# A perceiver block on eight cores: ring loads issued by ScalarE, a ring of three slots, 51 resident FFN pieces

## The diff under test

ScalarE issues the ring's loads, the first three behind `x2_ready` and the others between its GELUs; SyncE issues everything else in one order without the ring. The ring has 3 slots, 51 pieces are resident, and 13 are streamed (pieces 0, 5, ... 60). The projected queries, and later x1, lie in the slot of `zT`. `LATER_BEHIND` goes: each `bc_w` piece is issued when its slot is spent.

```diff
-        RING = 4
+        RING = 3
-        R_FREE = 15
+        R_FREE = 16
-        xc, xcT, kT, qT = (slots(RES + i) for i in range(4))
+        xc, xcT, kT = (slots(RES + i) for i in range(RING))
+        qT = slots(R_ZT)
-        RING_BEHIND = R_WO + 5
-        LATER_BEHIND = {4: 1, 5: 1, 8: 1, 12: 1}
 # SyncE
-            for r in range(RING_BEHIND):
+            for r in range(R_B):
                 load_resident(r)
-            for turn in range(RING):
-                load_through_ring(turn)
-            for r in range(RING_BEHIND, R_B):
-                load_resident(r)
+            sp.wait_ge(x2_ready, 2)
             for k in range(KD):
                 sp.dma_start(gate_slot[k], gate_w[:, k]).then_inc(gate_in[k], 16)
-                if k % 2:
-                    load_through_ring(RING + k // 2)
-            r = R_B
-            for turn in range(RING + KD // 2, STREAMED):
-                while r < RES and resident[r] < through_ring[turn][1]:
-                    load_resident(r)
-                    r += 1
-                load_through_ring(turn)
-            for r in range(r, RES):
+            for r in range(R_B, RES):
                 load_resident(r)
...
-            for turn in range(STREAMED, len(through_ring)):
-                load_through_ring(turn)
-                for _ in range(LATER_BEHIND.get(turn - last_begins, 0)):
-                    load_later()
-            while later:
-                load_later()
+            for k in range(KD):
                 sp.wait_ge(used, used_to(LAST, resident[k]))
                 sp.dma_start(bc_slot[k], bc_w[:, k]).then_inc(bc_in[k], 16)
 # ScalarE
+            act.wait_ge(x2_ready, 2)
+            for turn in range(RING):
+                act.dma_start(slots(RES + turn), ffn_w[through_ring[turn][1]]).then_inc(ring_in[turn], 16)
...
+            def load_through_ring(turn):
+                if turn >= RING:
+                    act.wait_ge(used, used_to(*through_ring[turn - RING]))
+                act.dma_start(slots(RES + turn % RING), ffn_w[through_ring[turn][1]]).then_inc(ring_in[turn % RING], 16)
+
+            def reload(step, first, end):
+                for h in streamed:
+                    turn = ring_turn(step, h) + RING
+                    if first <= h < end and turn < len(through_ring):
+                        load_through_ring(turn)
+
             for step in range(STEPS):
+                heard = 0
                 for i in range(CHUNKS):
+                    reload(step, heard, (i + 1) * PER + i)
+                    heard = (i + 1) * PER + i
                     act.wait_ge(hsum_ready, CHUNKS * step + i + 1)
                     nc.scalar.activation(hidT[i], hidT[i], ACT.Gelu).then_inc(hidT_ready, 1)
+                if step < LAST:
+                    reload(step, heard, HALVES)
             act.wait_ge(used, used_to(LAST, END_H - 1))
             nc.scalar.activation(gt, ps[:, GATE * BANK:(GATE + 2) * BANK], ACT.Tanh, scale=0.5).then_inc(gt_ready, 1)
             copy(x2_copy, ps[:, X2 * BANK:(X2 + 2) * BANK]).then_inc(x2_copied, 1)
+            reload(LAST, heard, HALVES)
```

More of the change, by code:

```diff
@@ L318, in load_resident @@
                 sp.dma_start(slots(r), ffn_w[resident[r]]).then_inc(res_in[r % IN_FLIGHT], 16)
[L320 to L325, removed]
-            for r in range(RING_BEHIND):
+            for r in range(R_B):
                 load_resident(r)
-            for turn in range(RING):
-                load_through_ring(turn)
-            for r in range(RING_BEHIND, R_B):
+            sp.wait_ge(x2_ready, 2)
+            for k in range(KD):
+                sp.dma_start(gate_slot[k], gate_w[:, k]).then_inc(gate_in[k], 16)
+            for r in range(R_B, RES):
                 load_resident(r)
             for k in range(KD):
-                sp.dma_start(gate_slot[k], gate_w[:, k]).then_inc(gate_in[k], 16)
-                if k % 2:
-                    load_through_ring(RING + k // 2)
-            r = R_B
-            for turn in range(RING + KD // 2, STREAMED):
-                while r < RES and resident[r] < through_ring[turn][1]:
-                    load_resident(r)
-                    r += 1
-                load_through_ring(turn)
-            for r in range(r, RES):
-                load_resident(r)
-            later = list(range(KD))
-            def load_later():
-                k = later.pop(0)
                 sp.wait_ge(used, used_to(LAST, resident[k]))
                 sp.dma_start(bc_slot[k], bc_w[:, k]).then_inc(bc_in[k], 16)
-            last_begins = ring_turn(LAST, streamed[0])
-            for turn in range(STREAMED, len(through_ring)):
-                load_through_ring(turn)
-                for _ in range(LATER_BEHIND.get(turn - last_begins, 0)):
-                    load_later()
-            while later:
-                load_later()
             sp.wait_ge(bc_row_zero, 1)
```

## What the kernel has to compute

```python
x = x + xattn(ln(x), ctx)                 # Wq, Wk, Wv, Wout
x = x + scan(ln(x))                       # a diagonal complex recurrence, B, C, D
n = ln(x)                                 # x from here on is n's source
x_norm  = layer_norm(n) * in_gamma + in_beta
thought = x_norm[:, -1, :] @ agg_w + agg_b          # one row for each batch entry
for _ in range(4):                                  # the four FFN steps
    t = layer_norm(thought) * pn_gamma + pn_beta
    t = gelu(t @ d1_w + d1_b)                       # 1024 -> 4096
    thought = thought + (t @ d2_w + d2_b)           # 4096 -> 1024
broadcast = thought @ bc_w + bc_b
gate = sigmoid(n @ gate_w + gate_b)
x = x + layer_norm(n + gate * broadcast) * out_gamma + out_beta
```

## Baseline

| what | us |
|---|---|
| median of 3 runs | 286.15 (285.27 to 288.37) |
| the profiled execution's own time | 283.95 |
| its span, slowest core (core 7) | 282.1 |
| spans of the 8 cores | 276.0 to 282.1 |
| TensorE busy in the span | 238.7 (85%) |
| DMA in the chain that ended last | 18% of the span |

### Its profile

The page is one execution under the profiler, slowest core; times in us unless marked ns, Lnnn a source line. Parts: engine busy times, 40 slices in busy tenths (PEclk is TensorE's granted clock), DMA queues, the critical chain, the costliest instruction groups (busy, mean ns, idle before and its releaser), DMA issues.

```text
span 282.1 us, 5460 instructions; the slowest of 8 cores (276.0 to 282.1 us)
## 1 busy us (share of the span) xinstructions
PE 238.7 (85%) x2440; PEld 110.2 (39%) x2440; DVE 70.8 (25%) x230; ACT 18.4 (7%) x35; POOL 22.6 (8%) x40
## 2 busy tenths in 40 slices
PE   7699875998873967999995966899999999989980
PEld 2599833443730421232331322323552345215630
DVE  2237064005266431010010000431043104301145
ACT  1024030000300100000000000000000000002001
POOL 7000003000600101000000000010001000120000
PEclk9688896689999575999988999799999999999995
DMA  5999999999999996999999999768877787999911
GB/s 143 334 315 330 340 328 347 336 343 345 333 304 335 323 342 173 306 318 340 339 336 346 326 312 339 250 210 286 287 231 243 274 292 236 258 325 358 354 69 74
DMA packets 20982, 82.36 MB, mean 292 GB/s; under 512 B 2744, under 2 KB 2888, under 8 KB 18912
## 3 DMA queue, kind: packets, MB, share of 16 engines
q1 hardware_dynamic: 20668, 82.02, 88.2%
q10 hardware_dynamic: 292, 0.01, 0.1%
HBM read 81.50 MB, written 0.52 MB: 291 GB/s over the span
## 4 chain that ended last, share of the span: by engine, by line
PE 57%; DMA 18%; issue 10%; DVE 9%; SPq 2%; POOL 2%; DVEq 0%; POOLq 0%; ACT 0%
PE ps L963 18%; DMA mem<-in_ffn_w_dram 15%; PE ps L944 11%; PE ps L857 7%; PE ps L809 6%; PE ps L927 5%; DMA mem<-in_WkT_dram 3%; PE ps L799 2%; PE ps L902 2%; SPq L318 2%; PE ps L871 1%; PE ps L880 1%; PE ps L828 1%; POOL mem L407 1%; PE ps L776 1%
## 5 line engine op out<-in xcount | busy, mean ns | idle before, releaser
L944 PE MATMUL ps<-mem 128*4 128x256 f32 (+1 forms) x1216 | 63.0, 356 | 9.4 <-DMA mem<-in_ffn_w_dram 9.2
L963 PE MATMUL ps<-mem 128*4 128x512 f32 (+1 forms) x512 | 61.8, 610 | 4.4 <-DVE mem L683 2.9
L944 PEld LDWEIGHTS ps<-mem 128*4 128x4 f32 x1216 | 31.4, 88 | 41.3 <-DMA mem<-in_ffn_w_dram 17.3
L963 PEld LDWEIGHTS ps<-mem 128*4 128x4 f32 (+1 forms) x512 | 12.7, 89 | 46.9 <-issue 43.3
L785 PE MATMUL ps<-mem 128*128 128x256 f32 (+1 forms) x54 | 24.8, 573 | 2.4 <-POOL mem L383 1.6
L407 POOL TENSOR_TENSOR mem<-mem 128x1 f32<-128x1 f32 (+1 forms) x10 | 7.8, 785 | 221.5 <-DVE mem L658 149.4
L673 DVE STREAM_TRANSPOSE mem<-ps 128x512 f32<-128x512 f32 x8 | 5.7, 717 | 55.9 <-PE ps L963 55.9
L857 PE MATMUL ps<-mem 128*128 128x512 f32 x32 | 18.5, 752 | 0.8 <-DVE mem L608 0.8
L725 DVE SCALAR_TENSOR_TENSOR mem<-ps,mem 128x128 f32<-128x128 f32 x4 | 1.4, 338 | 69.9 <-PE ps L944 69.9
L809 PE MATMUL ps<-mem 128*128 128x128 f32 x128 | 16.5, 299 | 0.0
L809 PEld LDWEIGHTS ps<-mem 128*128 128x128 f32 x128 | 16.4, 215 | 0.0
(11 more groups left out here) (146 smaller groups left out, 135.2 us busy)
## 6 DMA issues: line engine op xcount, KB each, us to landing
mem<-in_ffn_w_dram SPq DMA_DIRECT2D x106, 512.0 KB, 13.4
mem<-in_WqT_dram SPq DMA_DIRECT2D x4, 1024.0 KB, 15.5
mem<-in_WoT_dram SPq DMA_DIRECT2D x4, 1024.0 KB, 26.7
mem<-in_agg_w_dram SPq DMA_DIRECT2D x4, 1024.0 KB, 19.8
mem<-in_gate_w_dram SPq DMA_DIRECT2D x8, 512.0 KB, 10.9
mem<-in_bc_w_dram SPq DMA_DIRECT2D x8, 512.0 KB, 8.5
mem<-in_WkT_dram SPq DMA_DIRECT2D x1, 1024.0 KB, 9.2
mem<-in_WvT_dram SPq DMA_DIRECT2D x1, 1024.0 KB, 21.2
```

The source lines that it names most:

```text
L944: last = nc.tensor.matmul(out[32 * n:32 * n + NB, :], hidT[i][:, at, :], piece_of(step, h)[:, n * W4 + cols.start:n * W4 + cols.stop], sta ...
L963: last = nc.tensor.matmul(hid_bank(step, i)[32 * j:32 * j + through, :], tT[:, k, 0:through], piece_of(step, h)[:, j % 2 * H4:(j % 2 + 1) ...
```

## Forecast, written ahead of the run

It took transfers to bound the first and last FFN steps, TensorE the middle ones. Step one ending about 2 us later and another 2 to 3 us in the last step led to 290.5 us, range 285.0 to 294.5.

## Measured

Run time went up by 3.4%.

The changed kernel takes 293.28 us (292.36 to 294.43, 6 runs), the kernel before 284.6 us over six runs. The ratio is 1.0342, 95% interval 1.0291 to 1.0393: slower by 3.4%. Some executions show one die's cores at a lower granted clock and are some per cent longer; ratios leave them out, so this one isn't the quotient of the two medians (1.0305). The profiled execution of the changed kernel took 293.06 us; its slowest core's span is 291.3 us (286.8 to 291.3 over the cores).

A forecast was written before the change was run, and what follows sets the result against it.

The forecast's parts named there:

- the early fetch: End of first step: ScalarE's ring fetches the second step's first pieces while residents are missing, taking 3.2 to 4.8 us.
- SyncE, standing still until piece 0 was used: First step: SyncE issued its next ring load only at 109.81 us, losing 2.4 us of transfers that the new order keeps.
- the reloads saved in the middle steps: Middle steps: TensorE is busy 28.2 of 28.3 us, so the three reloads saved there are worth nothing.
- two queues share evenly: Last step: with bc pieces beside the ring, a ring piece costs 3.2 us where one is wanted every 2.2 us.
- this slip in the last step: Last step: ring pieces slip 1 us each; less slack and bound, 2 to 3 us over the 1.3 us of waits before.
- the slack of the first pieces: Last step: spare time of the first ring pieces, subtracted from the slip of 1 us a piece; no size of its own.
- a bound that the step's 18 transfers set: Last step: a limit set by all 18 pieces, subtracted from the slip of 1 us a piece; no size of its own.

## Review

### Why the time came out slower, and which steps of the prediction held

The kernel became 3.4% slower (ratio 1.0342, 1.0291 to 1.0393; medians 284.6 and 293.28 us). The main cause is that loads which nobody needs yet now run on a second DMA queue beside the loads that TensorE is waiting for. In the last FFN step these are the eight pieces of `bc_w` (the bc pieces), which SyncE issues at once and which are used behind the step, and ScalarE's ring, the slots through which 13 of the 64 weight pieces are loaded anew in each step: with both queues busy the engines of core 7 gave 49.8% of their time to the bc pieces and 44.3% to the ring. One queue had moved the loads as they were issued, the bc pieces between the ring's and behind them; between two queues nothing came first. Three parts were measured one by one:

- The bc pieces' burst beside the ring. Done alone on the kernel before, it cost 2.0% (1.0176 to 1.023) and took the last step from about 31 to 39.3 us; putting the bc pieces into the ring's queue took the changed kernel's last step from 38.1 to 32.9 us and the ratio to 1.0239. Spreading the bc pieces to their old places but leaving them in the other queue took the last step to 36.8 us and won back next to nothing of the time (ratio 1.0317): the order within one queue mattered more than the place in time.
- The second step's first pieces, fetched by the ring's queue while the first step still lacked some of its own (the residents, the 51 pieces that are loaded once and stay). On every core two of them were issued before the last resident had landed, the third behind it. Putting all three behind the residents ended the first step 3.2 us earlier (178.4 to 175.2 us) and took 3.55 us off the time.
- Three slots in place of four. Alone on the kernel before it costs 1.0% (0.44 to 1.55%), in the third and the last step; given back last, it brought the ratio from 1.0118 to 0.9972 (0.9922 to 1.0022).

The burst and the missing slot alone on the kernel before and the early fetch's 1.2% add to 4.2%. Undone one after another, the burst, the early fetch and the missing slot give back 1.0%, 1.2% and 1.5%, so the two that come from the second queue are 2.2 of 3.7%. Each figure is good to about half a per cent, so neither sum contradicts the whole; that the burst and the missing slot share waits of the last step is likely, as both delay ring pieces there, and not shown. With all three undone ScalarE still issues the ring but for the loads put behind the residents, and the time is that of the kernel before.

The prediction, 290.5 us with a range of 285.0 to 294.5 and slower as the likeliest side, held the time. Part of that is luck: it set out from the 286.15 us of the three runs known then, where six runs give 284.6, so it forecast 4.4 us more and 8.7 came. Step by step:

- That SyncE, standing still until piece 0 was used, costs 2.4 us of transfers, which the new order keeps: this failed. The gap was real on the one core that was read, where the DMA share fell to 0.77 and 0.62 in the four microseconds before and behind SyncE's next ring load. On the other seven cores of the same execution the shares around that moment are 0.98 to 1.04 and 0.85 to 0.98. With that stand removed and the three parts above undone, the first step ended no earlier (175.8 us on the median core, against 175.2 in the profile of the kernel before with three slots on the same chip, and 175.0 in that of the kernel before), and the time didn't fall measurably (ratio 0.9972, 0.9922 to 1.0022, where 2.4 us less would be 0.9916). On core 7 itself the changed kernel's first step did end 1 us earlier (180.2 to 179.2), in spite of the early fetch. But the time is the slowest core's, and the next slowest had a span of 280.4 us beside core 7's 282.1, so no more than 1.7 us of it could count. The step read the kernel from its slowest core alone.
- That the early fetch of two to three pieces takes 3.2 to 4.8 us: held at its lower end, with two pieces, 3.2 us of the first step and 3.55 us of the time. Without the gain to set against it the first step's end moved by 3.4 us on the median core, where the prediction had it at about 2 (its own terms, 3.2 to 4.8 less 2.4, give 0.8 to 2.4).
- That the reloads saved in the middle steps are worth nothing: held; with four slots and 14 reloads the third step takes 28.4 us. What they were paid with was left out: the lead of a ring load shrank from 18 pieces to 15, and the third step went from 28.4 to 30.2 us (28.9 with three slots alone).
- That two queues share evenly, so that a ring piece costs 3.2 us where one is wanted every 2.2: held, 49.8% to 44.3% on core 7 (the ring's part is 39.7% to 45.3% over the cores). On core 7 the waits for the ring's pieces 15, 20, 25 and 35 end 3 to 5 us apart, or 7 us for two pieces.
- That this slip in the last step, less the slack of the first pieces and a bound that the step's 18 transfers set, costs another 2 to 3 us: this is the term that was mis-sized. The last step went from 30.7 to 38.1 us, 7.4 us, of which 5.2 go with the bc pieces in the ring's queue. The bound supposes that the DMA engines stay full to the end of the step, so that the sum of the transfers caps the slip. They don't: the waits came while the bc pieces were moved ahead of need, and what followed them went at TensorE's own pace. On core 7 TensorE needed 14 us more after its last wait, which ended at 262.88 us (6 to 10 us on the others), and over the last 7 of them the engines ran at a share of 0.32. Its four waits are 1.16 + 0.51 + 1.96 + 2.34 = 6.0 us where there were 1.3, and behind the last of them the granted clock is 0.78 over 7 us, by estimate 0.22 x 7 = 1.5 us more: together 6.2 of the 7.7 us by which core 7's last step grew.

So the sum landed 2.8 us short of the time that was measured, by a gain that wasn't there on most cores and a loss taken at less than half its size, with a start too high by 1.6 us that hid some of it. The chosen direction stood on the two mechanisms that did hold: the early fetch and the even share.

The Trainium skill says of issuing from several engines that all DMAs run on the same 16 DMA engines and interleave, whoever started them, and that only the time to issue is saved (DMA: Bandwidth & Descriptors, section "Issuing engines are not separate DMA queues"). The traces here agree: with the ring on ScalarE's queue and the three parts undone, the ratio is 0.9972, and its interval (0.9922 to 1.0022) includes no change.

### What to carry to other kernels

Where TensorE waits for transfers, as in the first and the last step here, the order within one queue decided what came first, and two queues shared the engines about evenly (49.8% to 44.3%) whatever was due. So before a load moves to a second queue, look at what is due on the first at that moment, and keep loads that can wait behind those that can't, in the same queue. In a stage that waits for transfers, a prefetch for the next one belongs behind the stage's last piece. And a gap in the trace of the slowest core is worth a look at two others before it enters a sum.

### What the runs showed of the hardware that was not expected

The end of a stretch bound by transfers isn't set by the engines' mean share. In the changed kernel TensorE still waited for a piece of the first step until 176.97 us (core 7, TensorE's timeline), but most of the 16 DMA engines had already run dry (windows of core 7, the last two columns DMA share and GB/s):

```profile
171.00:173.00 2.00, 0.93 (x11) 0.31 (x11) 0.00 (x0) 0.00 (x0) 0.00 (x0) 1.00 0.90 307
173.00:175.00 2.00, 1.25 (x12) 0.59 (x12) 0.00 (x0) 0.00 (x0) 0.00 (x0) 1.00 0.27 100
175.00:177.00 2.00, 0.40 (x6) 0.03 (x8) 0.00 (x0) 0.00 (x0) 0.00 (x0) 1.00 0.04 12
```

```profile
176.97 2.44 PE L934 MATMUL ps<-mem 128*4 128x128 f32 x48 [1.60 <-DMA mem<-in_ffn_w_dram]
```

The semaphore of that piece's load counts 16 parts; in the trace they landed one by one from 171.0 to 176.9 us, and TensorE went on behind the last. All eight cores of the changed kernel have a DMA share of 0.25 or less over 175 to 177 us, and core 0 of the kernel before shows such a tail too. Why some engines fall behind wasn't tried.
